# A stage moved into the attention's units, denominators divided on POOL, and the router folded into the output weights

## The chip, the cores and the metric

The kernel runs on one core of a Trainium2 chip. Its time is the device time of one execution in microseconds (us). Engines are named as in the profile: PE (TensorE, with PEld for its weight loads), ACT (ScalarE), DVE (VectorE), POOL (GpSimd) and SP, the queue that issues nearly all DMAs.

## The reference, cut to what matters

The input x is 8 x 1024 tokens of 256 numbers. One layer norm feeds two branches whose outputs are multiplied and added to x. The first branch is a causal attention with rotary positions over the whole width; the second is a block of causal attention (rotary per head) and a mixture of eight experts, each behind an RMS norm. Both attentions have 16 heads of 16.

```python
xn = _layernorm(x)
s = _L0_attn_ref(xn, Wq, Wk, Wv, Wo, bo)          # softmax(q k^T / 4) v, then @ Wo.T + bo
# _L0_ffn_ref:
h = xn + _mha(_rmsnorm(xn, g1), w_qkv, w_o)       # softmax(q k^T / 4) v, then @ w_o
y = h + _moe(_rmsnorm(h, g2), w_router, w1, w2)   # top 2 of 8 experts, 320 places for each
out = x + s * _silu(y)
```

In `_moe`, logits = rmsnorm(h) @ w_router, probs = softmax(logits), each token goes to its two best experts, each expert keeps its 320 highest gates, and its output is relu(x w1) w2 times the gate. `_rmsnorm(x, w)` is w * x / sqrt(mean(x*x) + eps).

## The kernel before, in words

The program is a row of blocks, each of which ends before the next begins. On every engine the order of work is written out by hand; semaphores join the engines.

1. `project` takes chunks of 512 tokens, in quarters of 128, as a pipeline over chunks. DVE makes the layer norm (`xn`) and the squares for the RMS norm, POOL raises the mean square to the power -0.5 (`rstd`, L273, and `rrms`, L278), ACT multiplies `xr` = `xn` x `rrms`, POOL adds the rotated `rx`. PE transposes `xn`, `rx` and `xr` (L443, six transposes a quarter), then multiplies queries and keys of the second branch (L455), the values of both (L462) and queries and keys of the first branch (L468). DVE rotates the second branch's q and k by head (L351 to L356). q and k are split into three bf16 parts and stored (`qk_scratch`), and v is stored with 16 more columns per head, a one and fifteen zeros (`v_scratch`).
2. `attend` runs 64 units (two attentions x 8 sequences x 4 groups of 4 heads; the MoE block's attention is the first 32). A unit is nine steps of four score tiles. In a step PE makes, for each of the four heads, a score tile in one of three banks of `st` (L667) and a part of the next unit's row maxima (`sm`, L626 and L644), and behind the second head the product with the values of the step two before (`acc`, L684). ACT takes the exponential of each score tile (L734), POOL masks the tiles on the diagonal (L792, steps 0, 1, 2, 7 and 8), DVE finds row maxima (L761, L768), and POOL splits them in three parts (L777 to L780). PE turns the parts into rows (L654), ACT copies the rows (L716), and SP moves them into the next unit's `qs` (L595). The outputs of a unit are copied by ACT (`yo`, L722) and stored by SP with their denominators, undivided (`y_scratch`, L589). SP waits in its queue order: per unit it waits for the last value product, loads the unit three ahead (L582, L584: 13 DMAs), stores, and then waits for the mask rows.
3. `block_mid` is the stage behind the first attention. Per chunk of 512 tokens it loads `y_scratch`, transposes it (L843), divides by the denominators on DVE (L872, L875), transposes back (L852), multiplies by w_o (L861), adds `xn` (L1037), makes the RMS norm (L1044, L975, L1057), stores z and the normed h, transposes h (L994) and multiplies by the router weights (L1002) to `logits`. The class `HeadsOut` holds the first half of this.
4. `route` finds the two experts of each token and each expert's 320 tokens; `experts` gathers the rows of `h_scratch`, runs the two matrices, and adds to `z_scratch`.
5. `finish` does for the second attention what `HeadsOut` did for the first, multiplies by silu(z) and adds x, in chunks of 512 tokens with two buffers.

## Time and profile before

| | |
|---|---|
| median of 3 runs | 3019.64 us (3016.38 to 3024.14) |
| the profiled execution | 3023.33 us, its span 3021.6 us |
| busy PE / DVE / ACT / POOL | 2648.0 / 2192.4 / 1650.8 / 735.8 us |
| mean granted TensorE clock | 0.928 of full |
| HBM | 217.77 MB read, 154.27 MB written |

The profile is one execution. A busy PE is not a PE at its peak: matmuls are pipelined and their ends are modelled, so the time of many is read from their starts. Idle time of an engine that isn't the bound costs nothing.

### The profile page before, as it was taken

To read this page: it belongs to the slowest core of one execution; us is meant where nothing else is said; L and a number is where in the kernel's file an instruction comes from. 1 tells how busy PE (TensorE), PEld (TensorE's weight loads), DVE (VectorE), ACT (ScalarE), POOL (GpSimd) and SP (SyncE) were. 2 spreads that over 40 slices of the span, in tenths; PEclk is the share of its full clock that TensorE was granted. 3 is DMA by queue.
4 is the path that set the end of the run, shared out by engine and by line. 5 is a ranking of instruction groups with operands and counts; after the bars stand their busy time and mean duration, and the time that the engine had idled before them with its cause. 6 is when DMAs were issued, how large, how long until landed. Compare 5 with 4: busy or idle time off the path is not lost. (4 is left out here: it accounts for less than half of the span.)

```text
span 3021.6 us, 50279 instructions
## 1 busy us (share of the span) xinstructions
PE 2648.0 (88%) x17882; PEld 1389.3 (46%) x17882; DVE 2192.4 (73%) x3458; ACT 1650.8 (55%) x3171; POOL 735.8 (24%) x912
## 2 busy tenths in 40 slices
PE   6999994899999999999999999999998891247877
PEld 4666661344444444444444444444443781135566
DVE  6988875677777777777777777777773676694155
ACT  3565550577777777777777777777777220001122
POOL 4555542112112112211211211211212010002523
PEclk9999995899999999999999999999999895556988
DMA  5888889366566566566566567556550881002587
GB/s 166 232 235 234 233 226 157 57 104 91 91 102 92 92 100 96 90 98 101 87 96 105 84 94 106 86 92 106 89 89 30 272 273 28 0 0 74 111 298 263
DMA packets 372129, 376.32 MB, mean 125 GB/s; under 512 B 44672, under 2 KB 292736, under 8 KB 371936
## 3 DMA queue, kind: packets, MB, share of 16 engines
q1 hardware_dynamic: 365552, 359.62, 58.0%
q0 software_dynamic: 6384, 14.11, 2.1%
q8 instruction: 123, 2.02, 0.3%
q14 instruction: 70, 0.57, 0.1%
HBM read 217.77 MB, written 154.27 MB: 123 GB/s over the span
## 5 line engine op out<-in xcount | busy, mean ns | idle before, releaser
L761 DVE TENSOR_REDUCE b_block_max<-b_sm 128x8 f32<-128x1024 f32 x1152 | 1356.9, 1219 | 408.1 <-PE b_sm L644 407.4
L734 ACT ACTIVATE b_probs<-b_st 128x512 f32<-128x512 f32 x2304 | 1239.2, 599 | 517.8 <-PE b_st L667 517.0
L626 PE MATMUL b_sm<-b_ks,b_qs 96*128 96x512 bf16 (+3 forms) x3072 | 886.5, 331 | 58.0 <-DVE b_block_max L761 32.2
L667 PE MATMUL b_st<-b_qs,b_ks 99*128 99x512 bf16 (+3 forms) x3072 | 878.7, 328 | 12.9 <-DMA b_qs<-b_mrows 9.8
L684 PE MATMUL b_acc<-b_probs,b_vv 128*32 128x512 f32 (+3 forms) x6144 | 614.7, 495 | 1.4 <-POOL b_probs L792 1.1
L792 POOL TENSOR_SCALAR_AFFINE_SELECT b_probs<-b_probs 128x1024 f32<-128x1024 f32 (+1 forms) x320 | 292.1, 913 | 1217.4 <-ACT b_probs L734 1217.4
L667 PEld LDWEIGHTS b_st<-b_qs,b_ks 99*128 99x128 bf16 x3072 | 278.8, 98 | 596.6 <-ACT b_probs L734 330.4
L626 PEld LDWEIGHTS b_sm<-b_ks,b_qs 96*128 96x128 bf16 x3072 | 299.5, 98 | 263.5 <-DVE b_block_max L761 68.2
L644 PE MATMUL b_sm<-b_mask,b_neg_ident 128*128 128x256 bf16 (+1 forms) x1280 | 325.7, 254 | 0.0
L684 PEld LDWEIGHTS b_acc<-b_probs,b_vv 128*32 128x32 f32 x6144 | 135.3, 108 | 161.4 <-issue 124.0
L644 PEld LDWEIGHTS b_sm<-b_mask,b_neg_ident 128*128 128x128 bf16 x1280 | 125.3, 98 | 70.1 <-issue 3.1
L1437 ACT ACTIVATE e_xet<-e_ps,e_g2c 128x320 f32<-128x320 f32 x16 | 7.6, 524 | 255.1 <-PE e_ps L1397 255.1
L468 PE MATMUL a_ps<-a_xt,a_w 128*128 128x512 f32 x256 | 122.0, 599 | 12.4 <-DVE a_main_rest L363 12.3
L455 PE MATMUL a_ps<-a_w,a_xt 128*128 128x512 f32 x256 | 122.7, 602 | 0.0
L462 PE MATMUL a_ps<-a_w,a_xt 128*128 128x256 f32 x512 | 121.3, 380 | 0.0
L462 PEld LDWEIGHTS a_ps<-a_w,a_xt 128*128 128x128 f32 x512 | 97.7, 191 | 41.1 <-issue 31.2
L1160 PE MATMUL d_ps<-d_hits,d_ones 128*128 128x24 f32 x30 | 9.3, 399 | 104.2 <-DVE d_hits L1239 104.2
L252 POOL TENSOR_TENSOR a_main_parts<-a_main_rest,a_main_parts 128x512 bf16<-128x512 f32 x64 | 74.3, 1161 | 78.2 <-ACT a_main_parts L389 78.2
L252 POOL TENSOR_TENSOR a_turned_parts<-a_turned_rest,a_turned_parts 128x512 bf16<-128x512 f32 x64 | 88.4, 1381 | 15.2 <-ACT a_turned_parts L389 15.2
L886 ACT COPY f_out_ynt<-f_ps 128x256 f32<-128x256 f32 x64 | 23.8, 372 | 122.6 <-PE f_ps L852 121.4
L886 ACT COPY c_out_ynt<-c_ps 128x256 f32<-128x256 f32 x64 | 23.8, 372 | 117.1 <-PE c_ps L852 117.1
L1367 POOL DMA_INDIRECT e_xe<-h_scratch,gather_row x24 | 23.1, 964 | 265.3 <-POOLq L1137 254.0
(184 smaller groups left out, 2752.0 us busy)
## 6 DMA issues: line engine op xcount, KB each, us to landing
b_qs<-qk_scratch SPq DMA_DIRECT2D x384, 128.0 KB, 6.7
b_ks<-qk_scratch SPq DMA_DIRECT2D x384, 128.0 KB, 7.2
v_scratch<-a_vst SPq DMA_DIRECT2D x128, 256.0 KB, 3.6
b_vv<-v_scratch SPq DMA_DIRECT2D x64, 512.0 KB, 10.7
y_scratch<-b_yo SPq DMA_DIRECT2D x64, 512.0 KB, 11.9
qk_scratch<-a_main_parts SPq DMA_DIRECT2D x128, 192.0 KB, 3.0
qk_scratch<-a_turned_parts SPq DMA_DIRECT2D x128, 192.0 KB, 3.3
c_out_yt<-y_scratch SPq DMA_DIRECT2D x16, 1024.0 KB, 7.1
```

The lines of the kernel that those rows point to most:

```text
L252: nc.gpsimd.tensor_tensor(out=parts[q % 2][:, 2, :], in0=rest[q % 2][:, :], in1=parts[q % 2][:, 1, :], op=ALU.subtract).then_inc(lo, 1)
L455: last = nc.tensor.matmul(ps[:, 4, :], xt[half][:, 2, k, tok], w2[:, k, 0:2 * E], start=(k == 0), stop=(k == KC - 1))
L462: last = nc.tensor.matmul(ps[:, 5, a * E:(a + 1) * E], xt[half][:, src, k, tok], w[:, k, 2 * E:3 * E], start=(k == 0), stop=(k == KC - 1))
L468: last = nc.tensor.matmul(ps[:, 6, :], w1[:, k, q * P:(q + 1) * P], xt[half][:, 1, k, :], start=(k == 0), stop=(k == KC - 1))
L626: return nc.tensor.matmul(out[:, col:col + n], qs[r][0:SROWS, h, t * P:(t + 1) * P], ks[r][0:SROWS, h, first:first + n], start=start, stop ...
L644: last = nc.tensor.matmul(diagonal, neg_ident[:, :], mask[:, 0:diagonal.shape[1], :], start=False, stop=True, skip_group_check=True)
L667: last = nc.tensor.matmul(st[:, uses % BANKS, col:col + w], ks[r][0:MASK_TERM, h, j * P:(j + 1) * P], qs[r][0:MASK_TERM, h, 512 * (half + ...
L684: last = nc.tensor.matmul(acc[VW * h:VW * (h + 1), 512 - w:512], vv[u % RING][:, j, VW * h:VW * (h + 1)], probs[(STEPS * u + of) % PBUFS][ ...
L734: nc.scalar.activation(probs[n % PBUFS][:, h, :], st[:, uses % BANKS, :], ACT.Exp).then_inc(st_read, 1)
L761: nc.vector.tensor_reduce(to, of, AX.X, ALU.max).then_inc(sm_read, 1)
L792: nc.gpsimd.affine_select(out=at, in_=at, compare_op=ALU.is_ge, fill=0.0, base=0, pattern=pattern, channel_multiplier=-1).then_inc(mask_do ...
L886: self.nc.scalar.copy(self.ynt[t % 2][:, :, :], self.ps[:, 2 + t % 2, 0:KC * P].rearrange("p (k t) -> p k t", k=KC)).then_inc(self.ynt_rea ...
```

## The change

- The values get 16 columns of ones behind each head, so `acc` holds each denominator 16 times, in rows under the head's 16 rows. SP moves the 16 rows of outputs and the 16 of denominators of each head from `yo` into two tiles for a pair of units, `pair_y` and `pair_den` (8 DMAs a unit). POOL raises the denominators to the power -1 (`invert`) and multiplies (`norm`), in four quarters of 256 columns, in steps 5 and 6 of the even unit that follows. The divided pair is stored already transposed (`yn_scratch`).
- `block_mid` and `HeadsOut` are gone. In units 6 to 37 of `attend`, steps 1 and 4, PE multiplies one tile of 128 divided outputs by `wo_routed`, 264 columns: w_o, and w_o @ (g2 x w_router). The result takes a bank of `st`. ACT copies it, POOL adds `xn` to the first 256 columns and the logits of `xn` to the last 8, ACT squares and sums z two steps after the product, and SP stores z twice (`z_scratch` and `h_scratch`, the latter no longer normed).
- `project` makes w_o @ (g2 x w_router) at its start and the logits of `xn` per quarter on PE. `xr` is gone: `rrms` is applied to q and k by DVE's products and to v by ACT's copy.
- `route` makes the RMS factor from the sums (POOL's power over 64 columns) and multiplies logits and gates by it.
- `finish` loads the divided outputs, half the bytes, with three buffers, and works on whole chunks.
- The loops of `project` and `finish` are unrolled.

```diff
+def route_output_weights():
+    dve.wait_ge(wo_flipped, 1)
+    nc.vector.tensor_copy(wo_t[:, :, :], ps[:, 2, :].rearrange("p (f e) -> p f e", f=KC)
+                          ).then_inc(wo_turned, 1)
+    dve.wait_ge(wo_done, 1)
+    nc.vector.tensor_copy(wo_routed[:, :, E:], ps[:, 3, 0:KC * EXPERTS]
+                          .rearrange("p (k n) -> p k n", k=KC)).then_inc(wo_turned, 1)
...
+dve.wait_ge(rsq, 2 * c + 2)
+scale = rrms[c % RRMS][:, t:t + 1]
+nc.vector.scalar_tensor_tensor(ra_v, qk, scale, cos, ALU.mult, ALU.mult)
+nc.vector.scalar_tensor_tensor(rb_v[:, :, 0::2], qk[:, :, 1::2], scale, sin[:, :, 0::2],
+                               ALU.mult, ALU.mult)
...
 def step(chunk, q):
-    if q == 3 and chunk(2):
-        _, half, c = chunk(2)
-        at_least(act, flipped, CT * (c - 1))
-        act.wait_ge(rsq, 2 * c + 2)
-        for t in range(CT):
-            last = nc.scalar.mul(xr[half][:, t, :], xn[half][:, t, :], rrms[:, t:t + 1])
-        last.then_inc(xr_ready, 1)
...
+v = ps[:, 5, :].rearrange("p (a h d) -> p a h d", a=2, d=HD)
+nc.scalar.activation(vst[half][:, 0, q, :, 0:HD], v[:, 0, :, :], ACT.Copy,
+                     scale=rrms[c % RRMS][:, q:q + 1])
+nc.scalar.copy(vst[half][:, 1, q, :, 0:HD], v[:, 1, :, :]).then_inc(v_read, 1)
+if q == CT - 1:
+    act.wait_ge(logits_done, c + 1)
+    nc.scalar.copy(x_logits[:, CT * c:CT * (c + 1), :],
+                   ps[:, 2, 0:CT * EXPERTS].rearrange("p (t n) -> p t n", n=EXPERTS)
+                   ).then_inc(logits_read, 1)
...
-pe.wait_ge(w_ready, KC + 2)
+pe.wait_ge(w_in, 16 * W_LOADS)
+for f in range(KC):
+    for k in range(KC):
+        last = nc.tensor.transpose(ps[:, 2, f * E + k * P:f * E + (k + 1) * P],
+                                   wo_routed[:, k, f * P:(f + 1) * P], ident[:, :])
+last.then_inc(wo_flipped, 1)
+pe.wait_ge(w_ready, 3 * KC + 2)
+pe.wait_ge(wo_turned, 1)
+for k in range(KC):
+    for f in range(KC):
+        last = nc.tensor.matmul(ps[:, 3, k * EXPERTS:(k + 1) * EXPERTS],
+                                wo_t[:, f, k * P:(k + 1) * P], wr[:, f, :],
+                                start=(f == 0), stop=(f == KC - 1))
+last.then_inc(wo_done, 1)
...
     pe.wait_ge(rx_ready, c + 1)
-    pe.wait_ge(xr_ready, c + 1)
 at_least(pe, xt_ready, CT * c + q - 1)
-for s, src in enumerate((xn[half], rx[half], xr[half])):
...
 at_least(pe, v_read, s)
-for a, (src, w) in enumerate(((2, w2), (0, w1))):
-    for k in range(KC):
-        last = nc.tensor.matmul(ps[:, 5, a * E:(a + 1) * E], xt[half][:, src, k, tok],
-                                w[:, k, 2 * E:3 * E], start=(k == 0), stop=(k == KC - 1))
+for k in range(KC):
+    last = nc.tensor.matmul(ps[:, 5, :], xt[half][:, 0, k, tok], wv[:, k, :],
+                            start=(k == 0), stop=(k == KC - 1))
 last.then_inc(v_done, 1)
+if q == 0:
+    pe.wait_ge(wo_turned, 1)
+    at_least(pe, logits_read, c)
+for k in range(KC):
+    last = nc.tensor.matmul(ps[:, 2, q * EXPERTS:(q + 1) * EXPERTS], xt[half][:, 0, k, tok],
+                            wr[:, k, :], start=(k == 0), stop=(k == KC - 1))
+if q == CT - 1:
...
+NORM_STEPS_AT = {5: (0, 1), 6: (2, 3)}
+MID_SLOTS = UB
+MID_UNIT = 6
+MID_TILES = {1: 0, 4: 1}
...
-def store(u):
+def move(u):
+    p = u // 2
     sp.wait_ge(y_ready, 2 * (u + 1))
-    sp.dma_start(y_d[u, :, :], yo[u % 2][:, :, :].rearrange("p b c -> p (b c)")
-                 ).then_inc(y_out[u % 2], 16)
+    at_least(sp, pair_out[p % 2], 16 * (p // 2))
+    for h in range(GH):
+        at = slice(64 * (u % 2) + HD * h, 64 * (u % 2) + HD * (h + 1))
+        for dst, row in ((pair_y, VW * h), (pair_den, VW * h + HD)):
+            sp.dma_start(dst[p % 2][at, :], yo[u % 2][row:row + HD, :, :]
+                         .rearrange("p b c -> p (b c)")).then_inc(y_moved[u % 2], 16)
+def store(p):
+    sp.wait_ge(normed, 4 * (p + 1))
+    sp.dma_start(yn_d[p, :, :], pair_y[p % 2][:, :]).then_inc(pair_out[p % 2], 16)
...
+def load_mid(slot):
+    b, at = slot // GROUPS, slice(2 * P * (slot % GROUPS), 2 * P * (slot % GROUPS + 1))
+    for k in range(KC):
+        p = KC * b + k
+        sp.wait_ge(pair_out[p % 2], 16 * (p // 2 + 1))
+    if slot >= 2:
+        sp.wait_ge(st_read, mid_uses(slot - 2, 1) + 1)
+        sp.wait_ge(z_ready, 2 * (slot - 1))
+    sp.dma_start(yt[slot % 2][:, :, :], yn_d[KC * b:KC * (b + 1), :, at].rearrange("k p t -> p k t")
+                 ).then_inc(yt_in[slot % 2], 16)
+    sp.dma_start(xn[slot % 2][:, :, :], xn_d[mid_rows(slot), :].rearrange("(t p) e -> p t e", p=P)
+                 ).then_inc(yt_in[slot % 2], 16)
+def store_mid(slot):
+    sp.wait_ge(z_ready, 2 * (slot + 1))
+    for to in (z_d, h_d):
+        sp.dma_start(to[mid_rows(slot), 0:E].rearrange("(t p) e -> p t e", p=P),
+                     z[slot % 2][:, :, 0:E]).then_inc(z_out[slot % 2], 16)
 def rows(u):
     sp.wait_ge(st_read, row_uses(u) + 1)
...
+        store(u // 2 - 1)
     if u:
-        sp.wait_ge(pv_done, STEPS * u)
+        move(u - 1)
         if u + RING - 1 < UNITS:
+            sp.wait_ge(pv_done, STEPS * u)
             load(u + RING - 1)
-        store(u - 1)
+    if mid_slot(u + 1) is not None:
+        load_mid(mid_slot(u + 1))
     if u + 1 < UNITS:
         rows(u + 1)
-store(UNITS - 1)
+    if mid_slot(u) is not None:
+        store_mid(mid_slot(u))
+store(UNITS // 2 - 1)
+sp.wait_ge(dump_out, 16)
...
+def mid(slot, tile):
+    uses = mid_uses(slot, tile)
+    pe.wait_ge(st_read, uses - BANKS + 1)
+    if tile == 0:
+        pe.wait_ge(yt_in[slot % 2], 32 * (slot // 2 + 1))
+    for k in range(KC):
+        last = nc.tensor.matmul(st[:, uses % BANKS, 0:OW], yt[slot % 2][:, k, tile * P:(tile + 1) * P],
+                                wo_routed[:, k, :], start=(k == 0), stop=(k == KC - 1))
+    last.then_inc(st_ready, 1)
...
+    uses = mid_uses(slot, tile)
+    act.wait_ge(st_ready, uses + 1)
+    if tile == 0 and slot >= 2:
+        act.wait_ge(z_out[slot % 2], 32 * (slot // 2))
+        act.wait_ge(logits_ready, 2 * (slot - 1))
+        act.wait_ge(ssq_ready, 2 * (slot - 1))
+    nc.scalar.copy(z[slot % 2][:, tile, :], st[:, uses % BANKS, 0:OW]).then_inc(st_read, 1)
+def square(slot, tile):
+    t = 2 * slot + tile
+    act.wait_ge(z_ready, t + 1)
+    at_least(act, ssq_ready, t - 1)
+    nc.scalar.activation(junk[t % 2][:, :], z[slot % 2][:, tile, 0:E], ACT.Square,
+                         accum_out=ssq[:, t:t + 1]).then_inc(ssq_ready, 1)
...
+def invert(p, q):
+    at = slice(T // 4 * q, T // 4 * (q + 1))
+    if q == 0:
+        for n in range(2):
+            pool.wait_ge(y_moved[n], 16 * 2 * GH * (p + 1))
+    nc.gpsimd.tensor_tensor(out=pair_den[p % 2][:, at], in0=pair_den[p % 2][:, at], in1=minus_one[:, :],
+                            op=ALU.pow).then_inc(inverted, 1)
+def norm(p, q):
+    at = slice(T // 4 * q, T // 4 * (q + 1))
+    pool.wait_ge(inverted, 4 * p + q + 1)
+    nc.gpsimd.tensor_tensor(out=pair_y[p % 2][:, at], in0=pair_y[p % 2][:, at],
+                            in1=pair_den[p % 2][:, at], op=ALU.mult).then_inc(normed, 1)
+def norms(p, s):
+    for q in NORM_STEPS_AT[s]:
+        invert(p, q)
+    for q in NORM_STEPS_AT[s]:
+        norm(p, q)
+def mid(slot, tile):
+    t = 2 * slot + tile
+    pool.wait_ge(st_read, mid_uses(slot, tile) + 1)
+    nc.gpsimd.tensor_tensor(out=logits[:, :, t], in0=z[slot % 2][:, tile, E:],
+                            in1=x_logits[:, t, :], op=ALU.add).then_inc(logits_ready, 1)
+    nc.gpsimd.tensor_tensor(out=z[slot % 2][:, tile, 0:E], in0=z[slot % 2][:, tile, 0:E],
+                            in1=xn[slot % 2][:, tile, :], op=ALU.add).then_inc(z_ready, 1)
 def diagonal(u, s):
     pool.wait_ge(st_read, score_uses(u, s, GH - 1) + 1)
...
+    nc.gpsimd.tensor_tensor(out=rrms[:, :], in0=ms[:, :], in1=neghalf[:, :], op=ALU.pow).then_inc(rsq, 1)
 @block.scalar
...
+chain(v.tensor_tensor(full(logits), full(logits), over_experts(rrms[:, :]), ALU.mult))
 chain(v.tensor_reduce(top[:, :], logits[:, :, :].rearrange("p e t -> p t e"), AX.X, ALU.max))
...
+b, half, r = c // 2, c % 2, c % BUFS
+pair = KC * (B + b)
+at_least(sp, projected, CT * (c - BUFS + 1))
+sp.dma_start(yn[r][:, :, :], yn_d[pair:pair + KC, :, half * CH:(half + 1) * CH]
+             .rearrange("k p t -> p k t")).then_inc(yn_in[r], 16)
+at_least(sp, g_ready, c - BUFS + 1)
+sp.dma_start(z[r][:, :, :], z_d[rows(c), :].rearrange("(t p) e -> p t e", p=P)).then_inc(z_in[r], 16)
+at_least(sp, res_ready, c - BUFS + 1)
+sp.dma_start(xin[r][:, :, :], x[rows(c), :].rearrange("(t p) e -> p t e", p=P)).then_inc(x_in[r], 16)
```

## Rows read from the trace of the kernel before

**Rows 1.** The page's part 2: busy tenths in 40 slices
```profile
PE   6999994899999999999999999999998891247877
...
DMA  5888889366566566566566567556550881002587
```

**Rows 2.** Windows: length; busy PE, PEld, DVE, ACT, POOL; PE clock, DMA share, GB/s
```profile
0.00:478.60 478.60, 412.44 (x1664) 263.78 (x1664) 375.09 (x788) 251.54 (x449) 247.18 (x201) 0.97 0.80 219
478.60:2341.40 1862.80, 1796.15 (x13632) 768.62 (x13632) 1404.86 (x1667) 1295.17 (x2496) 364.21 (x580) 0.98 0.60 92
2341.40:2509.60 168.20, 148.60 (x1024) 133.64 (x1024) 111.41 (x416) 41.55 (x96) 17.74 (x19) 0.93 0.77 254
...
2868.70:3021.60 152.90, 115.09 (x640) 99.14 (x640) 87.70 (x256) 40.41 (x81) 46.53 (x64) 0.86 0.82 278
560.00:2260.00 1700.00, 1671.49 (x12846) 722.28 (x12844) 1317.31 (x1566) 1221.12 (x2355) 328.86 (x541) 1.00 0.62 95
```

**Rows 3.** Waits, 560 to 2260 us: who waited for whom, total, times, longest
```profile
ACT b_probs L734 <- PE b_st L667: 479.8, 546, 1.5
...
PE b_sm L626 <- DVE b_block_max L761: 28.5, 60, 0.7
```

**Rows 4.** The chain of waits, last stage: start, length, what
```profile
2883.96 0.86 PE f_ps L861 x4
...
2885.26 0.22 PE f_ps L852 x2
```

**Rows 5.** ScalarE's groups of instructions: busy, mean ns of one, idle before
```profile
L734 ACT ACTIVATE b_probs<-b_st 128x512 f32<-128x512 f32 x2304 | 1239.2, 599 | 517.8 <-PE b_st L667 517.0 <-issue 0.5
...
L886 ACT COPY c_out_ynt<-c_ps 128x256 f32<-128x256 f32 x64 | 23.8, 372 | 117.1 <-PE c_ps L852 117.1
```

**Rows 6.** POOL's groups of instructions by shape
```profile
L1542 POOL TENSOR_TENSOR f_res<-f_s,f_x 128x256 f32<-128x256 f32 x64 | 46.5, 728 | 108.9 <-DVE f_s L1582 108.9
...
L975 POOL TENSOR_TENSOR c_rrms<-c_ms,c_neghalf 128x4 f32<-128x4 f32 x16 | 16.1, 1009 | 141.3 <-DVE c_ms L1049 141.3
L778 POOL TENSOR_TENSOR b_rest<-b_top,b_mparts 128x32 f32<-128x32 f32 x64 | 15.7, 245 | 5.4
```

**Rows 7.** Timeline of POOL, one unit of the attention
```profile
1411.97 0.64 POOL L792 TENSOR_SCALAR_AFFINE_SELECT b_probs<-b_probs 128x512 f32<-128x512 f32 x1 [10.02 <-ACT b_probs L734]
...
1418.07 0.64 POOL L792 TENSOR_SCALAR_AFFINE_SELECT b_probs<-b_probs 128x512 f32<-128x512 f32 x1 [1.92 <-ACT b_probs L734]
...
1429.88 0.24 POOL L780 TENSOR_TENSOR b_mparts<-b_rest,b_mparts 128x32 bf16<-128x32 f32 x1
1440.14 0.63 POOL L792 TENSOR_SCALAR_AFFINE_SELECT b_probs<-b_probs 128x512 f32<-128x512 f32 x1 [10.01 <-ACT b_probs L734]
```

**Rows 8.** Timeline of SP's DMA issues in the same unit
```profile
1419.69 0.33 SPq L582 DMA_DIRECT2D b_qs<-qk_scratch  x1
...
1425.22 0.43 SPq L584 DMA_DIRECT2D b_vv<-v_scratch  x1
...
1435.14 2.51 SPq L595 DMA_DIRECT2D b_qs<-b_mrows  x3
```

**Rows 9.** DMA issues: KB of one, median us to landing
```profile
f_out_yt<-y_scratch SPq DMA_DIRECT2D x16, 1024.0 KB, 8.1
...
b_qs<-b_mrows SPq DMA_DIRECT2D x192, 8.0 KB, 2.3
```

**Rows 10.** Timeline at the attention's end
```profile
2337.77 0.58 ACT L722 COPY b_yo<-b_acc 128x512 f32<-128x512 f32 x1 [2.36 <-PE b_acc L684]
```

**Rows 11.** Timeline, end of the middle stage
```profile
2498.06 1.95 PE L1002 MATMUL c_ps<-c_wr,c_ht 128*128 128x8 f32 x16 [0.49 <-ACT c_ht L1020]
```

**Rows 12.** The page's part 5: two of PE's groups
```profile
L684 PE MATMUL b_acc<-b_probs,b_vv 128*32 128x512 f32 (+3 forms) x6144 | 614.7, 495 | 1.4 <-POOL b_probs L792 1.1
...
L468 PE MATMUL a_ps<-a_xt,a_w 128*128 128x512 f32 x256 | 122.0, 599 | 12.4 <-DVE a_main_rest L363 12.3
```

**Rows 13.** ScalarE's groups again, one load of tables
```profile
L398 ACT ACT_TABLE_LOAD x1 | 1.3, 1283 | 16.8 <-POOL a_rrms L278 16.8
```

More of the change, by code:

```diff
@@ L46 @@
 BIG = 3e38
-def apart(engine, sem, value, passed):
-    engine.wait_ge(sem, value)
-    engine.sem_inc(passed, 1)
 def looped(engine, count, body):
@@ L67, in at_least, with over_quarters @@
         engine.wait_ge(sem, value)
-def over_quarters(engine, step, first, loop_end, end):
+def over_quarters(step, first, end):
     def turn(b):
@@ L79, in chunk @@
                 bb, hh = b + (half + d) // 2, (half + d) % 2
-                return (bb, hh, 2 * bb + hh) if not isinstance(b, int) or 0 <= bb < B else None
+                return (bb, hh, 2 * bb + hh) if 0 <= bb < B else None
             for q in range(4):
                 step(chunk, q)
-    for b in range(first, 1):
-        turn(b)
-    with engine.Fori(1, loop_end) as b:
-        turn(b)
-    for b in range(loop_end, end):
+    for b in range(first, end):
         turn(b)
@@ L177, in chunk_rows, with run @@
             return bass.ds(b * T + half * CH, CH)
-        def run(engine, step):
-            over_quarters(engine, step, -1, B - 2, B + 1)
+        def run(step):
+            over_quarters(step, -1, B + 1)
         with nc.Block() as block:
@@ L226, in step @@
                         store_parts(at[0], at[1], p, 0, turned_lo, turned_parts, turned_out)
-                run(sp, step)
+                run(step)
                 for half in range(2):
@@ L281, in step @@
                             load(chunk(4)[0], chunk(4)[1])
-                run(pool, step)
+                run(step)
             @block.vector
@@ L480, in step @@
                         last.then_inc(turned_done, 1)
-                run(pe, step)
+                run(step)
 RING = 4
@@ L524, with mid_slot, count_score_banks, mid_uses @@
 ROW_STEP, ROW_AFTER = 6, 1
+NORM_STEPS_AT = {5: (0, 1), 6: (2, 3)}
+MID_SLOTS = UB
+MID_UNIT = 6
+MID_TILES = {1: 0, 4: 1}
+OW = E + EXPERTS
+def mid_slot(u):
+    return u - MID_UNIT if 0 <= u - MID_UNIT < MID_SLOTS else None
+def count_score_banks():
+    order = [("row", 0)]
+    for n in range(ALL_STEPS):
+        u, s = divmod(n, STEPS)
+        for h in range(GH):
+            order.append(("score", u, s, h))
+            if h == ROW_AFTER:
+                if s == ROW_STEP and u + 1 < UNITS:
+                    order.append(("row", u + 1))
+                if s in MID_TILES and mid_slot(u) is not None:
+                    order.append(("mid", mid_slot(u), MID_TILES[s]))
+    return {use: n for n, use in enumerate(order)}
+SCORE_BANK_USE = count_score_banks()
 def score_uses(u, s, h):
-    past = (s, h) > (ROW_STEP, ROW_AFTER) and u < UNITS - 1
-    return 1 + (GH * STEPS + 1) * u + GH * s + h + past
+    return SCORE_BANK_USE["score", u, s, h]
 def row_uses(u):
-    return score_uses(u - 1, ROW_STEP, ROW_AFTER) + 1 if u else 0
-def attend(nc, identity, causal_mask, qk_d, v_d, y_d):
+    return SCORE_BANK_USE["row", u]
+def mid_uses(slot, tile):
+    return SCORE_BANK_USE["mid", slot, tile]
+def attend(nc, identity, causal_mask, qk_d, v_d, yn_d, xn_d, z_d, h_d, wo_routed, x_logits, logits, ssq):
     with ExitStack() as ctx:
@@ L1523, in _ @@
-                for half in range(2):
-                    heads.load(sp, 0, half)
-                    load(z, z_d, z_in, 0, half)
-                    load(xin, x, x_in, 0, half)
-                over_out_quarters(sp, step)
-                for half in range(2):
-                    sp.wait_ge(out_out[half], 16 * B)
+                sp.dma_start(wo[:, :, :], w_out_t.rearrange("(k p) n -> p k n", p=P)).then_inc(w_in, 16)
+                sp.dma_start(bo[:, :], bo_rows.broadcast_to((P, E))).then_inc(w_in, 16)
@@ new lines, in _ @@
+                for c in range(BUFS):
+                    load(c)
+                for c in range(CHUNKS):
+                    sp.wait_ge(res_ready, c + 1)
+                    sp.dma_start(out[rows(c), :].rearrange("(t p) e -> p t e", p=P), res[c % BUFS][:, :, :]
+                                 ).then_inc(out_out[c % BUFS], 16)
+                    if c + BUFS < CHUNKS:
+                        load(c + BUFS)
+                for n in range(BUFS):
+                    sp.wait_ge(out_out[n], 16 * len(range(n, CHUNKS, BUFS)))
@@ new lines, in _ @@
+            @block.tensor
+            def _(pe):
+                pe.wait_ge(w_in, 32)
+                for c in range(CHUNKS):
+                    pe.wait_ge(yn_in[c % BUFS], 16 * (c // BUFS + 1))
+                    at_least(pe, taken, c - 1)
+                    for t in range(CT):
+                        for k in range(KC):
+                            last = nc.tensor.matmul(ps[:, CT * (c % 2) + t, 0:E], yn[c % BUFS][:, k, t * P:(t + 1) * P],
+                                                    wo[:, k, :], start=(k == 0), stop=(k == KC - 1))
+                        last.then_inc(projected, 1)
```

494 lines of the change are left out of this document (152 added, 342 removed).

## The prediction

> **What bounds the kernel now.** I read the page first. TensorE stands at nine tenths or more through all the slices of the attention; the DMA engines stand at eight to nine tenths in the first, the middle and the last stage, and at five to seven in the attention [rows 1]. The page's chain of waits reaches back only into the last stage, so I cut the span at the first instruction of each block of the program and asked for the busy times between the cuts [rows 2]: projection 478.6 us, attention 1862.8, the stage behind the first attention 168.2, last stage 152.9; routing and experts, 359 us from 2509.6 to 2868.7, hardly change. In the steady part of the attention (560 to 2260 us) PE is busy 1671.5 of 1700 us. The waits of that stretch agree: ScalarE sits waiting for PE's score tiles for 479.8 us, and PE waits 28.5 us for VectorE, once in each of 60 units [rows 3]. So in the attention a microsecond of PE work is a microsecond of time, while ScalarE (1221 us busy), VectorE (1317) and POOL (329) have room. In the last stage the DMA engines set the time: 278 GB/s at a share of 0.82, PE busy 115 of 153 us [rows 2].
>
> **The change, part by part.**
>
> *The middle stage goes.* 168.2 us leave the span [rows 2]. What it did comes back elsewhere.
>
> *In the attention, PE.* Each of 64 tiles of 128 tokens now has its output projection there: two fp32 matmuls, 264 columns wide. The chain of waits shows one such pair, 256 wide, at 0.86 us [rows 4]; by columns 264/256 x 0.86 = 0.89 us. 64 x 0.89 = +57 us, nothing of it hidden, since PE is the bound. The tile in step 4 gives VectorE time to catch up just where PE now waits for it: 28.5/60 = 0.475 us a unit, in 32 units 15 us; I credit half, -8 (bounds 0 and -15).
>
> *In the attention, ScalarE.* Per tile one copy of 264 columns (0.37 us by the 256-wide copy [rows 5]) and one square of 256 columns, priced by the widest neighbour, an exponential of 512 columns, at no more than 0.60 [rows 5]. Twice in a unit that is under 2 us of some 8 us that ScalarE idles in a unit (479.8/60). PE hides it; without that cover it would be 64 us.
>
> *In the attention, POOL.* Per tile an add of 256 columns, 0.73 us, and one of 8 columns, at most 0.24 (32 columns) [rows 6]. Per pair of units there are four powers of 256 columns and four products (0.73 each). The room for them: in a unit POOL ends the split of the row maxima at 1430.12 and starts the next masking at 1440.14, 10.0 us; that masking is not needed at once, because the value product of a step is issued two steps later: the masking of step 7 ends at 1412.6, and PE comes to its product in the middle of the next unit's step 0, whose own masking starts at 1418.07, so some 3.3 us later by my estimate [rows 7]. A tile's PE time adds 0.9 us and a tile's adds take 1.0, so four powers of p us fit without harm while 4p + 2.9 < 13.2, or p < 2.6; above it every microsecond of p costs 4 us in each of 32 pairs, 128 us.
>
> *The price of p.* No row shows a power of 256 columns. The power of 4 columns takes 1.01 us, a subtraction of 32 takes 0.24, an addition of 256 takes 0.73 [rows 6]. Lower bound: 0.73. Upper bound: everything in the small power is paid by the column, 1.01/4 x 256 = 64.6 us. The two ends are far apart, and four columns can't separate a price of the instruction from one of the column. I take 1.01 + 0.73 = 1.74 us: the small power whole as a fixed price, and the columns at the price that they have in the addition, because the other rows of this engine differ in the fixed part and lie close together by the column (subtraction and addition: (728-245)/224 = 2.2 ns), while 250 ns a column would stand a hundredfold apart. Then 4 x 1.74 + 2.9 = 9.9 us, inside the 13.2, and the time is hidden. The rows speak only weakly here, so this price has a rival of its own.
> On the page of the Trainium skill "GPSIMD Engine Reference", section "Performance versus the Vector engine", the work of this engine is a loop per element, limited by about three operations a cycle once there are three or more; by that rule a power, which is many operations, pays by the column. The row of 4 columns neither shows nor excludes it; by the rule the sum ends where rival A does.
>
> *In the attention, queues.* SP gets per unit eight moves (yo to pair_y and pair_den) in front of the 13 loads, then two loads and two stores, and a store per pair; the whole-unit store goes. An issue takes 0.47 us start to start [rows 8], so the mask rows, issued 15 us behind the loads' start (1435.14 and 1419.69), still find SP free after 8 x 0.47 + 13 x 0.47 + 1 = 11 us. The added traffic is moves 0.5 MB (the old store's size), tile loads and stores 1.0 MB a unit, beside a DMA share of 0.62. The rows land in 2.3 us [rows 9] and have some 6 us to spare. I cost this at 0.
>
> *End of the attention.* From the end of the last copy (2338.35 [rows 10]) to the cut at 2341.4 [rows 2] the last store takes 3.1 us. Now: eight issues 3.8, landing 2.3 [rows 9], four powers and products 9.9, a store 3: 19, so +16.
>
> *Projection.* PE per quarter: two transposes of xr go, at 0.22 us for two of this size [rows 4]; four passes of router logits come, 16 of them in 1.95 us, so 0.49 [rows 11]. +0.27 x 64 = 17; half of PE's wait of 12.3 us for a_main_rest [rows 12] takes in some of it: +11 (bounds +5, +17). ScalarE loses the xr products, VectorE's products become fused ones of the same width (no row; between the same time and a half more, I take the same: VectorE has room here, 375 us busy against PE's 412 [rows 2]). The start: five more loads (2.4 us) ahead of VectorE's first scaling, then, before the first rope, four transposes (0.4), eight router passes (1.0), two VectorE copies (of 512 columns, 0.7, from ScalarE's 0.37 for 256 [rows 5], and of 16) and the hand-overs between them, on a PE whose clock is still low: some 5 us by estimate, +7.
>
> *Routing.* One product of 512 columns more; the new power of 64 columns runs beside the load of constants. +2 (by the column price of rival A up to 16).
>
> *Last stage.* Per chunk of 512 tokens the load of y is 1024 KB [rows 9], and z, x and the store are 512 x 256 fp32 numbers, 512 KB, each; the normalised outputs halve the first: 2.0 MB for 2.5. PE loses transposes, VectorE and POOL work on whole chunks. 16 chunks x 2.1 MB (2048 KB) = 33.6 MB at 278 GB/s [rows 2] are 121 us; with the first load's landing of about 4 us exposed I take 125, -28 (bounds -40, if three buffers raise the rate, and -10, if the chain of a chunk sets the pace).
>
> Sum: -168 + 57 - 8 + 16 + 11 + 7 + 2 - 28 = -111 us. The profiled execution took 3023.3 us (its span of 3021.6 and 1.7 around it), 3.7 above the median of 3019.6. 3023.3 - 111 = 2912 for such an execution, 2909 by the median; I say **2910**. Its own range, by the bounds above: 2875 to 2950.
>
> **Rivals.**
> *A, the power is paid by the column* (ends slower). At p = 2.6 + 111/128 = 3.5 us (13 ns a column) the gain is gone. At 8 us (an eighth of the full column price) the time is 2910 + 128 x 5.4 = 3600; at 64.6 us some 10,800. For it: the same 1.01 us at 4 columns is four times a subtraction of 32. Against: nothing else on this engine costs more than 2.3 ns a column.
> *B, the squares swap ScalarE's tables.* Nothing like a square runs between exponentials now; a load of tables took 1.28 us [rows 13]. If each square needs one before and one after, 64 x 2.6 = 164 us fall on ScalarE, of which 8/9 = 0.9 us a step is idle: 64 x 1.7 = 109 us reach PE, and the time is about 3020, no change. Against: copies, casts and the exponential follow each other in the attention, and the only load ahead of them is that one, at the first activation of all.
> The page "ScalarE: Activation LUTs" of the Trainium skill, section "Table sets: the hidden batching unit", has such a load whenever the set changes, and cheap functions in every set; the trace agrees for copies, and no run here shows a square.
> *C, the mask rows come late* behind the added traffic: each us late costs 63 us, and from 1.8 us on the kernel is slower. Against: the 6 us to spare.
>
> **Chances.** Forecast 0.67; A 0.25; B 0.05; C 0.03. The range: 2865 to 3080; it takes in the forecast's own range, B, C and the mild part of A (p up to 4 us), and leaves out 0.18 of A and some 0.02 below. About 0.3% (9 us) is what a measurement here can tell. Faster 0.68; within 0.3% 0.05 (most of B); slower 0.27 (A, half of C).
>
> **What would show it.** The row of the 128x256 power: under 2.6 us, step right; else A, and then PE's waits for POOL's masking, now 1.1 us in all [rows 12], would hold the loss. Copies in the attention from st (264 wide) near 0.38 us; no table loads there. PE still at nine tenths; the attention about 64 us longer, the projection 18, the last stage near 125. What would make it wrong most: the power.

## The result, and the profile after

The changed kernel takes 8035.78 us (median of 4 runs, 8031.47 to 8041.34) where the kernel before takes 3018.17 beside it: a ratio of 2.6594, interval 2.6542 to 2.6646. The forecast was 2910, its range 2865 to 3080: wrong in sign and by far. The profiled execution has a span of 8039.4 us and a mean granted clock of 0.657.

Cut into projection, attention, routing with the experts, and last stage, as in [rows 2], the span gives these rows (length; busy PE, PEld, DVE, ACT, POOL; PE clock, DMA share, GB/s). The last cut lies 3.4 us ahead of the first instruction of its block, so that stage is 105.0:

```profile
0.00:484.80 484.80, 426.17 (x1548) 233.82 (x1548) 377.49 (x794) 225.15 (x465) 243.35 (x200) 0.98 0.79 217
484.80:7567.30 7082.50, 2020.27 (x13888) 851.07 (x13888) 1415.97 (x1667) 1356.00 (x2688) 5779.70 (x966) 0.63 0.20 31
7567.30:7931.00 363.70, 176.31 (x922) 124.16 (x922) 214.90 (x333) 22.23 (x49) 70.88 (x50) 0.63 0.17 40
7931.00:8039.40 108.40, 67.69 (x256) 53.27 (x256) 39.35 (x32) 18.21 (x17) 37.59 (x16) 0.85 0.92 314
```

The whole loss is in the second line: the attention grew from 1862.8 us to 7082.5, and POOL is busy in 5779.7 of them. Before, it was busy 364.2 [rows 2]. Two rows from the groups of instructions of POOL say with what: the power that was never seen at this width, and the one of the routing.

```profile
L939 POOL TENSOR_TENSOR b_pair_den<-b_pair_den,b_minus_one 128x256 f32<-128x256 f32 x128 | 5275.9, 41232 | 8.7 <-DMA b_pair_den<-b_yo 8.7
...
L1078 POOL TENSOR_TENSOR d_rrms<-d_ms,d_neghalf 128x64 f32<-128x64 f32 x1 | 10.5, 10542 | 0.2 <-DVE d_ms L1127 0.2
```

One power of 256 columns takes 41.23 us, not 1.74. POOL's timeline shows a pair of units: two powers of a step are 82.44 us, and the masking of step 7 comes behind all four (start, length, what).

```profile
2163.58 82.44 POOL L939 TENSOR_TENSOR b_pair_den<-b_pair_den,b_minus_one 128x256 f32<-128x256 f32 x2
2245.99 1.41 POOL L945 TENSOR_TENSOR b_pair_y<-b_pair_y,b_pair_den 128x256 f32<-128x256 f32 x2
...
2248.20 82.44 POOL L939 TENSOR_TENSOR b_pair_den<-b_pair_den,b_minus_one 128x256 f32<-128x256 f32 x2
2330.61 1.41 POOL L945 TENSOR_TENSOR b_pair_y<-b_pair_y,b_pair_den 128x256 f32<-128x256 f32 x2
2331.97 1.70 POOL L971 TENSOR_SCALAR_AFFINE_SELECT b_probs<-b_probs 128x512 f32<-128x512 f32 x2
```

And PE's waits, in the attention (who waited for whom; total, times, longest):

```profile
PE b_acc L803 <- POOL b_probs L971: 3508.1, 32, 158.5
PE b_st L786 <- ACT b_probs L881: 1224.7, 27, 76.7
PE b_st L786 <- DMA b_qs<-b_mrows: 116.5, 45, 10.3
```

The first line, 1.1 us before [rows 12], is the value product that waits for the masking queued behind the powers, once in each of the 31 units that have powers (the 32nd wait is of 1.1 us). In 15 of these units the wait is some 152 us. In the other 16, which also hold tiles of the moved stage, it comes in two halves of some 76 us, and the first half is in the second line: there ScalarE waits in turn, since its square of step 6 needs POOL's sum of tile 1, which stands between the first two powers and the last two. The third line has nothing to do with POOL. It is rival C, at work beside rival A and hidden by it in the total.

### The profile page after: what moved, and what is told of

Read it like the earlier page. It is cut to its first block and busy times, and to the rows that moved or that the text cites. A ratio compares the mean times of both kernels' runs of the same rounds, so it can differ in the third digit from the quotient of the medians.

```text
span 8039.4 us, 45873 instructions
## 1 busy us (share of the span) xinstructions
PE 2690.4 (33%) x16614; PEld 1262.3 (16%) x16614; DVE 2047.7 (25%) x2826; ACT 1621.6 (20%) x3219; POOL 6131.5 (76%) x1231
## 5 line engine op out<-in xcount | busy, mean ns | idle before, releaser
L939 POOL TENSOR_TENSOR b_pair_den<-b_pair_den,b_minus_one 128x256 f32<-128x256 f32 x128 | 5275.9, 41232 | 8.7 <-DMA b_pair_den<-b_yo 8.7
L803 PE MATMUL b_acc<-b_probs,b_vv 128*32 128x512 f32 (+3 forms) x6144 | 669.9, 533 | 3508.4 <-POOL b_probs L971 3508.1
L786 PE MATMUL b_st<-b_qs,b_ks 99*128 99x512 bf16 (+3 forms) x3072 | 936.0, 348 | 1341.4 <-ACT b_probs L881 1224.7
L745 PE MATMUL b_sm<-b_ks,b_qs 96*128 96x512 bf16 (+3 forms) x3072 | 940.3, 350 | 42.9 <-DMA b_ks<-qk_scratch 25.3
L868 ACT ACTIVATE b_junk<-b_z 128x256 f32<-128x256 f32 x64 | 26.4, 413 | 1239.9 <-POOL b_z L959 1239.9
L763 PEld LDWEIGHTS b_sm<-b_mask,b_neg_ident 128*128 128x128 bf16 x1280 | 132.5, 104 | 77.7 <-issue 11.9
L483 PE MATMUL a_ps<-a_wv,a_xt 128*128 128x512 f32 x256 | 120.5, 593 | 0.0
```

Of the source, the lines that this page charges most:

```text
L483: last = nc.tensor.matmul(ps[:, 5, :], xt[half][:, 0, k, tok], wv[:, k, :], start=(k == 0), stop=(k == KC - 1))
L745: return nc.tensor.matmul(out[:, col:col + n], qs[r][0:SROWS, h, t * P:(t + 1) * P], ks[r][0:SROWS, h, first:first + n], start=start, stop ...
L763: last = nc.tensor.matmul(diagonal, neg_ident[:, :], mask[:, 0:diagonal.shape[1], :], start=False, stop=True, skip_group_check=True)
L786: last = nc.tensor.matmul(st[:, uses % BANKS, col:col + w], ks[r][0:MASK_TERM, h, j * P:(j + 1) * P], qs[r][0:MASK_TERM, h, 512 * (half + ...
L803: last = nc.tensor.matmul(acc[VW * h:VW * (h + 1), 512 - w:512], vv[u % RING][:, j, VW * h:VW * (h + 1)], probs[(STEPS * u + of) % PBUFS][ ...
L939: nc.gpsimd.tensor_tensor(out=pair_den[p % 2][:, at], in0=pair_den[p % 2][:, at], in1=minus_one[:, :], op=ALU.pow).then_inc(inverted, 1)
```

## The experiments

**What a power costs.** The kernel before, with one block ahead of it in which POOL does nothing but these, one after another (the code is shortened; `a` holds the base 3.7, `e1` and `e2` the exponents):

```
for cols in (4, 8, 16, 32, 64, 128, 256, 512):
    one(P, cols, a, e1, ALU.pow)       # base 3.7, exponent -1
for cols in (4, 16, 64, 256):
    one(P, cols, a, e2, ALU.pow)       # exponent -0.5
one(64, 256, a, e1, ALU.pow); one(16, 256, a, e1, ALU.pow)
one(P, 256, ones, e1, ALU.pow); one(P, 256, a, ones, ALU.pow)
for cols in (4, 16, 64, 256, 512):
    one(P, cols, a, e1, ALU.mult)
```

> The kernel before, with a block of its own ahead of the projection in which POOL does one operation after another on 128 partitions: powers with exponent -1 on 4 to 512 columns, with exponent -0.5 on 4 to 256, powers on 64 and on 16 partitions, of the base 1, with the exponent +1, and products of the same widths; VectorE takes three reciprocals of 64, 256 and 512 columns. Theory 1 (the column pays): the two rows of the changed kernel (10.54 us at 64 columns, 41.23 at 256) lie on a line of 0.37 + 0.16 us a column, and every power lies on it: 1.0 us at 4, 5.5 at 32, 20.8 at 128, 82 at 512, whatever base and exponent; a product of 256 stays at 0.73. Theory 2 (the values or the form of the operands pay): the slow row came of these denominators or of an exponent of -1; then exponent -0.5, exponent +1 or base 1 stand off the line by a factor of two or more. The reciprocals, by the line through 0.26 us at 16 columns and 0.55 at 64, about 1.7 us at 256. If fewer partitions make it proportionally cheaper, the price is one of elements; else of columns.

The groups of that block by shape (count | busy us, mean ns of one). A group of x2 or x3 holds one product beside its powers:

```profile
L1607 POOL TENSOR_TENSOR s_out<-s_a,s_e 128x512 f32<-128x512 f32 x2 | 83.4, 41700 | 0.2
L1607 POOL TENSOR_TENSOR s_out<-s_ones,s_e 128x256 f32<-128x256 f32 x1 | 41.2, 41232 | 0.1
L1607 POOL TENSOR_TENSOR s_out<-s_a,s_ones 128x256 f32<-128x256 f32 x1 | 41.2, 41232 | 0.1
L1607 POOL TENSOR_TENSOR s_out<-s_a,s_e 16x256 f32<-16x256 f32 x1 | 41.2, 41217 | 0.1
L1607 POOL TENSOR_TENSOR s_out<-s_a,s_e 128x128 f32<-128x128 f32 x1 | 20.8, 20780 | 0.1
L1607 POOL TENSOR_TENSOR s_out<-s_a,s_e 128x32 f32<-128x32 f32 x1 | 5.4, 5426 | 0.1
L1626 DVE RECIPROCAL s_vout<-s_a 128x256 f32<-128x256 f32 x1 | 1.7, 1695 | 0.0
L1626 DVE RECIPROCAL s_vout<-s_a 128x64 f32<-128x64 f32 x1 | 0.6, 552 | 2.9 <-POOL s_ones L1600 2.9
```

From 32 to 128 columns the price rises by (20.78 - 5.43)/96 = 0.160 us a column, and the line goes on to 256 (41.23 us), with about 0.3 us fixed. Base, exponent and the number of partitions (16 or 128) change nothing. Theory 1 holds: the power pays by the column, that is, by the numbers that each partition holds. VectorE's reciprocal of the same tile takes 1.70 us, a 24th.

**The power alone.** To the kernel before, on a tile that nobody reads, at the changed kernel's places:

```
 if s in DIAGONAL: diagonal(u, s)
+if s in EXTRA_AT and u % 2 == 0 and u >= 2:      # {5: (0, 1), 6: (2, 3)}
+    for q in EXTRA_AT[s]: extra_power(u // 2 - 1, q)
```

> The kernel before, with nothing added but four powers of 128x256 on POOL in every second unit (of a tile of its own that nobody reads), at the places where the changed kernel has them. Theory 1: POOL has 13.2 us of room there by the prediction, so each pair costs 165 - 13 = 152 us, 31 of them 4700, and PE at the lower clock some 100 to 200 more: 7750 to 7950, nearly the whole loss of the change without any of its other parts. Rival (the power is slow only beside the change's other work, its moves and loads): below 5000.

7820.85 us against 3017.66 for the kernel before: +4803 with no other part of the change. In the stretch from 700 to 7000 us PE's longest wait is for the same masking, in 30 units:

```profile
PE b_acc L690 <- POOL b_probs L798: 4564.6, 30, 152.2
```

Theory 1 holds: the power by itself makes 4803 of the 5018.

**POOL's room.** The same with 32 columns, to see how much POOL could do there unnoticed:

> The kernel before with the four powers of a pair of units added on POOL, on 32 columns each (5.43 us by the line measured). It asks for POOL's room. By the prediction 13.2 us of the 21.7 are free (that kernel has none of the other POOL work of the change): 31 pairs x 8.5 = 264, 3280. By what 256 columns cost there (4803 us = 31 x 155, of 165): a room of 10 us, 31 x 11.7 = 363, 3380. With no room at all 31 x 21.7 = 673, 3690.

3391.4 against 3022.4, +369 in 31 pairs. PE's longest wait from 560 us on, and the attention's window:

```profile
PE b_acc L690 <- POOL b_probs L798: 281.4, 31, 12.9
```

```profile
478.60:2710.00 2231.40, 1884.49 (x13608) 792.88 (x13608) 1407.35 (x1667) 1301.09 (x2494) 1033.39 (x705) 0.91 0.50 77
```

PE waits 281.4/31 = 9.1 us a pair of the 21.7 that the powers take, so 12.6 are free: nearly the 13.2 of the prediction. But PE is also busy 1884 us where it was 1796 [rows 2]: the granted clock is 0.91 over the attention where it was 0.98, since it falls to its lower level behind such waits. 281 + 88 = 369 is the whole loss. A wait of PE costs about a third more than its length here. The time is near the 3380 that was expected for a room of 10 us, but that is chance: the room is larger, and the slower clock makes up the difference.

**The change without the power.** One word is changed, `op=ALU.pow` to `op=ALU.mult`, so the division is left out.

> The changed kernel with the power replaced by a product of the same shape (denominators times -1), so that the division is left out and nothing else. Theory 1 (the power alone was mis-sized and the rest of the sum stands): with the stages already measured (projection +6, routing +8, last stage -48 in place of +18, +2, -28) and the attention as forecast (+65) the time is 2880, in any case 2865 to 2920. Rival (the rest of the change hurts the attention as well: the mask rows were late in 42 units of the changed kernel by 2.4 us each, 102 us in all, and would be late without the slow power too): some 60 units by 2.4 us, 145 more, about 3025.

3121.66 us, a ratio of 1.0329 to the kernel before (1.03 to 1.0358). So the power is not the whole loss: the change would have been slower even at no price for it. Theory 1 falls as put, and the rival, with 3025, names the right wait but is nearly 100 us short. The longest of PE's waits in the attention, and the attention's window:

```profile
PE b_st L786 <- DMA b_qs<-b_mrows: 170.9, 61, 11.3
```

```profile
485.60:2647.60 2162.00, 1936.33 (x13888) 826.56 (x13888) 1413.00 (x1667) 1348.44 (x2688) 597.10 (x967) 0.94 0.66 103
```

The DMA issues (count, KB each, median us to landing):

```profile
b_qs<-b_mrows SPq DMA_DIRECT2D x192, 8.0 KB, 8.8
```

PE's timeline at the seam of two units, and two windows there, of just before the wait and of soon after it:

```profile
1452.01 0.22 PE L763 MATMUL b_sm<-b_mask,b_neg_ident 128*128 128x128 bf16 x1
1455.31 0.39 PE L786 MATMUL b_st<-b_qs,b_ks 99*128 99x512 bf16 x1 [3.09 <-DMA b_qs<-b_mrows]
1455.54 0.38 PE L745 MATMUL b_sm<-b_ks,b_qs 96*128 96x512 bf16 x1
...
1457.92 0.61 PE L786 MATMUL b_st<-b_qs,b_ks 99*128 99x512 bf16 x1
1458.32 0.63 PE L745 MATMUL b_sm<-b_ks,b_qs 96*128 96x512 bf16 x1
```

```profile
1444.00:1452.00 8.00, 8.00 (x57) 3.13 (x57) 6.16 (x6) 5.64 (x13) 2.29 (x4) 1.00 1.13 153
1456.40:1460.00 3.60, 3.60 (x17) 1.23 (x17) 1.23 (x1) 1.66 (x3) 0.00 (x0) 0.56 0.03 13
```

The mask rows land in 8.8 us where they took 2.3 [rows 9], and PE stands at the first score of 61 units. Behind the wait its matmuls take 0.61 us in place of 0.38, and the granted clock is 0.56 where it was 1.00: most of that stretch at the lower level, 1.2 GHz. SP's timeline gives the reason. The first move of that unit, the first of its thirteen loads, the first of its two tile loads, and the rows:

```profile
1430.27 0.53 SPq L671 DMA_DIRECT2D b_pair_y<-b_yo  x1
...
1435.74 0.58 SPq L658 DMA_DIRECT2D b_qs<-qk_scratch  x1
...
1442.12 0.46 SPq L689 DMA_DIRECT2D b_yt<-yn_scratch  x1
...
1444.63 2.09 SPq L703 DMA_DIRECT2D b_qs<-b_mrows  x3
```

Before, the loads started 15 us ahead of the rows; now 9, with half a megabyte more (the tile loads) directly ahead. SP is free when the rows are ready, as predicted. It is their landing that queues.

The Trainium skill says ("DMA: Bandwidth & Descriptors", section "Queues, rings and completion order") that on each DMA engine the descriptors of an issuer's ring are consumed in ring order, though DMAs need not complete in the order of issue. The 8.8 us agree with the first half; no run here asks about the second.

**SP's order.** Without the power again, a unit's loads are issued ahead of its moves; then also the tile loads ahead of all (the diff is the second run's; the first leaves load_mid where it was):

```
+if mid_slot(u + 1) is not None:
+    load_mid(mid_slot(u + 1))
 if u:
-    move(u - 1)
     if u + RING - 1 < UNITS:
         sp.wait_ge(pv_done, STEPS * u)
         load(u + RING - 1)
+    move(u - 1)
-if mid_slot(u + 1) is not None:
-    load_mid(mid_slot(u + 1))
```

> The changed kernel without the power (a product in its place, so the division is left out), and the eight moves of a unit issued behind its thirteen loads instead of ahead of them. Without the power it took 3122, its PE waited 171 us for the mask rows in 61 units, and the rows landed in 8.8 us where they took 2.3 before. Theory 1 (the rows queue behind the data of the loads, which the moves push 5.5 us towards them): the loads start 5.5 us earlier, the waits of 2.1 us in the units without a tile of the moved stage vanish, those of 3.1 us in the 32 units with one (its two loads are still issued just ahead of the rows) stay in part: 3122 less some 100, about 3020. Theory 2 (it is the added volume, wherever it is issued): no change, 3110 to 3125.

> As the run before, and the two loads of the moved stage's tiles issued ahead of all others of the unit. Theory 1 (queue position): the mask rows land in 2 to 4 us again, the waits of 171 us go, and with them the stretches in which PE's granted clock falls behind a wait (PE is busy 1936 us in the attention where 1796 + 57 = 1853 were forecast): 3122 - 171 - 80 = 2870, with some waits left up to 2910. Theory 2 (volume): no better than 3110.

3102.03 and 3092.27 us (ratios 1.0269 and 1.0233, intervals 1.0248 to 1.029 and 1.0216 to 1.025). Both theories miss. PE's waits for the rows are gone (21 us in 14; 12.9 in one), yet the time hardly falls. In the second run, POOL's waits, then PE's:

```profile
POOL b_pair_den L939 <- DMA b_pair_den<-b_yo: 337.0, 31, 12.4
```

```profile
PE b_st L786 <- ACT b_probs L881: 105.9, 28, 7.7
PE b_acc L803 <- POOL b_probs L971: 47.5, 15, 4.1
```

And its DMA issues:

```profile
b_pair_den<-b_yo SPq DMA_DIRECT2D x256, 64.0 KB, 10.6
...
b_qs<-b_mrows SPq DMA_DIRECT2D x192, 8.0 KB, 4.8
```

Now the moves stand behind the loads and land in 10.6 us in place of 2.4, and POOL, which works in order, waits 11 us a pair for them at step 5, in front of its sum and its masking. The wait has been handed on: by POOL's late sum to ScalarE, by its late masking to PE, and PE stands 105.9 and 47.5 us for the two.

**The division on VectorE.** `nc.vector.reciprocal` of 256 columns takes the place of the power, and POOL keeps the products: first in the changed kernel's order, then with SP's new order and the four reciprocals of a pair spread over two units.

> The changed kernel with the denominators inverted by VectorE's reciprocal, one of 256 columns behind each of four row-maximum reductions of every second unit; POOL keeps the products. Theory 1: four reciprocals of about 1.7 us are 7 us in a pair of units in which VectorE idles some 12; each delays the next reduction by up to 1.7 us, and PE waits for a part of that, at most 4 x 1.2 us in 32 pairs (150 us), likely a third: 2880 + 0 to 60. The rival of the mask rows adds 145 here too: above 3000.

> The full computation: denominators inverted by VectorE's reciprocal (1.73 us each), the four of a pair spread over two units, five or six reductions apart, the products of POOL and the store of a pair correspondingly later, the moved stage two units later, and SP's order as in the run before. Theory 1: nopow's 2870 to 2910 plus little for VectorE (PE waited 110 us for it when the four came one behind the other, 0.86 us at a time; spread out, a delay of 1.7 us meets VectorE's slack of some 0.4 us a reduction in part): 2890 to 2960, faster than both kernels. Theory 2 (volume): above 3100.

3145.57 us (1.0416, 1.0395 to 1.0436) and 3076.32 (1.0185, 1.0166 to 1.0204). The first misses theory 1 and fits the rival: PE waits 87 us for the rows and 110 for VectorE. The second misses the 2890 to 2960 of theory 1 and stays below the 3100 of theory 2: VectorE stands 117.9 us, in 31 pairs, for the moves, as POOL did, and PE waits 146.3 for it.

**Everything late enough.** The first inversion of a pair comes some 28 us behind the unit's start, when the moves have landed. This was run without a division (POOL multiplies by -1 at the later steps), with one, and the latter with two buffers in the last stage (`BUFS = 2`). The cut shows the run with a division against the spread one.

```
-INVERT_AT = {(0, 5): 0, (0, 10): 1, (0, 15): 2, (1, 2): 3}    # (unit odd, reduction): quarter
+INVERT_AT = {(0, 13): 0, (0, 17): 1, (1, 3): 2, (1, 7): 3}
```

> As the run before without any division: POOL multiplies by -1 where the power stood, at the later steps. By theory 1 2870 to 2900; the difference from the run before is the price of the reciprocals on VectorE, 0 to 40 us. By theory 2 above 3000.

> The full computation as in the spread run, with the first inversion of a pair 4.5 steps later and the others after it, so that nobody waits for the moves: issued behind the loads they land in 10.7 us, about 28 us behind the unit's start, and in the spread run VectorE stood 118 us waiting for them (PE 146 us for VectorE), in the run with SP's order alone POOL 337 us (PE 155 us for POOL and ScalarE). Theory 1 (the loss without the power is nothing but an in-order engine or PE waiting for a transfer that stands behind the loads): with neither the rows nor the moves waited for, the attention is PE's 1853 us, the 67 that it idled before and an end of 16, about 1936; 3022 - 168 + 7 + 73 + 9 - 46 = 2897, with up to 40 for VectorE's reciprocals: 2890 to 2940. Theory 2 (the added work or volume itself costs more than PE's 57 us): above 3000.

> The full computation with late inversion, and two buffers for each load of the last stage in place of three. The stage took 105 us at 314 GB/s where 125 at 278 were forecast. If the third buffer raises the rate, it falls back towards 278 GB/s: +10 to +20 against the run with three. If the rate comes of whole-chunk transfers and of PE no longer transposing, within 5 us of it.

Without a division 2882.9 us (0.954, 0.9521 to 0.956), as expected: all the added work and traffic but the division is there, and hardly any engine waits for it (PE 14.3 us for the rows, in 8 waits), so it was the order and not the volume. Its attention and last stage:

```profile
486.20:2407.90 1921.70, 1850.89 (x13888) 814.56 (x13888) 1407.55 (x1667) 1337.90 (x2688) 601.79 (x967) 0.98 0.75 116
...
2775.70:2881.50 105.80, 65.89 (x256) 52.39 (x256) 39.58 (x32) 18.20 (x17) 37.64 (x16) 0.87 0.95 321
```

With the reciprocals 3014.65 (0.9974, 0.9964 to 0.9984), 132 more, far over my 0 to 40. By its number alone this run would fit theory 2 (above 3000); the run without a division, with the same volume, rules that out. PE's longest wait in the attention, and a stretch of VectorE's timeline:

```profile
PE b_sm L746 <- DVE b_block_max L920: 121.1, 145, 1.9
```

```profile
1634.54 2.35 DVE L920 TENSOR_REDUCE b_block_max<-b_sm 128x8 f32<-128x1024 f32 x2 [0.72 <-PE b_sm L764]
...
1645.70 1.74 DVE L902 RECIPROCAL b_pair_den<-b_pair_den 128x256 f32<-128x256 f32 x1
1647.36 3.42 DVE L920 TENSOR_REDUCE b_block_max<-b_sm 128x8 f32<-128x1024 f32 x3
```

In a plain step VectorE idles 0.72 us. A reciprocal of 1.74 leaves it 1.0 late, and PE waits some 0.8 us each time (121.1/145), with the slower clock behind it: it is busy 1882 us in the attention for 1851.

Two buffers in the last stage, against the same run with three, cost 40 us: 3054.85 (1.0112, 1.0094 to 1.0129), at least twice what I expected. The stage with three and with two:

```profile
2908.50:3015.60 107.10, 66.46 (x256) 52.55 (x256) 39.35 (x32) 18.20 (x17) 37.60 (x16) 0.88 0.94 317
```

```profile
2907.40:3057.10 149.70, 76.01 (x256) 59.88 (x256) 39.39 (x32) 18.18 (x17) 37.47 (x16) 0.74 0.72 227
```

**A reciprocal that fits.** Each reciprocal is cut into four of 64 columns, one behind every second reduction. There are three buffers for the pairs (`pair_y` too), and the products and the store come later:

```
...
+INVERT_AT = [(4, g) for g in (13, 15)] + [(5, g) for g in range(1, 17, 2)] + [(6, g) for g in range(1, 13, 2)]
...
-MID_UNIT = 8
+MID_UNIT = 9
...
-pair_den = [sb(f"pair_den{r}", [P, T]) for r in range(2)]
+pair_den = [sb(f"pair_den{r}", [P, T]) for r in range(3)]
```

> The full computation as in the late run, each reciprocal of 256 columns (1.73 us) cut into four of 64 (0.55 us by the row measured), one behind every second row-maximum reduction over two units; three buffers for the pairs, products and store later by as much. Without any division the same order took 2883, with four reciprocals of 256 columns 3015: PE waited 121 us for VectorE, 145 times, some 0.8 us behind each reciprocal, where VectorE idles 0.72 us in a step of the attention. Theory 1 (a reciprocal costs PE what it takes beyond that idle time): 0.55 us fits into 0.72, so most of the 132 us come back: 2885 to 2925. Theory 2 (PE pays for VectorE's whole added time): 16 x 0.55 = 8.8 us a pair in place of 6.9, 3040 to 3060.

2880.86 us, 0.954 of the kernel before (0.952 to 0.956). This is a little below the 2885 to 2925 of theory 1. The full computation is faster than both kernels, and as fast as without a division. PE's wait for VectorE, and the group of the reciprocals:

```profile
PE b_sm L749 <- DVE b_block_max L923: 16.5, 38, 0.7
```

```profile
L905 DVE RECIPROCAL b_pair_den<-b_pair_den 128x64 f32<-128x64 f32 (+1 forms) x500 | 272.8, 550 | 33.6 <-DMA b_pair_den<-b_yo 33.6
```

VectorE's added work rose from 222 us (128 reciprocals at 1.74) to 273, and the time fell by 134 us. The third buffer was not tried alone, but the run with whole reciprocals had hardly a wait that it could have taken away: VectorE stood for the moves once, 36.1 us, and PE for the rows once, 11.9.

## Why the prediction was wrong, step by step

*The price of p: the step that failed.* It took 1.74 us between the bounds 0.73 and 64.6; 41.23 was measured. The upper bound came from the right model, the price by the column; its 64.6 was too high mainly because some 0.3 us of the 1.01 at four columns is fixed. I took the fixed price since other operations of POOL cost 2 to 3 ns a column, but they say nothing of what a power costs. Rival A, at 0.25, was the case. Its formula, 128 us for each us of p above 2.6, gives 2910 + 128 x 38.6 = 7851; measured 8036. By the run of 32 columns, POOL's room was right (12.6 for 13.2) and the price of a wait was not: the clock behind it adds a third. The page "GPSIMD Engine Reference" of the Trainium skill, section "Performance versus the Vector engine", has the rule (a loop per element, three operations a cycle) that stood for A. The sweep agrees in its form, the price by the column. With one weak row for it, the step had no ground for chances of nearly 3 to 1.

*Queues: the second step that failed.* "6 us to spare", rival C at 0.03, cost "at 0". Without the power it was 171 us of waits and, with the clock behind them, 2162 us of attention for 1922 in late order: 240 us, more than the whole gain. I reckoned when SP is free to issue and took the landing (2.3 us) from a trace in which the loads stood 15 us ahead of the rows. The moves ahead of the loads push 2 MB of loads against them, and the landing takes 8.8. The 6 us themselves rested on no row: in the unit of [rows 8] the last of the three row issues starts at 1436.33 and PE's first score of the next unit at 1442.58, so with a landing of 2.3 there were 4. C alone, as the run without the power shows, makes the change slower than the kernel before.

*The rest of the sum* has the right sign in every term; its total is 29 us short, most of it in the last stage. (The bounds given add up to 2885 to 2942, not quite the 2875 to 2950 of the text.) By the run in late order:

| term | forecast | measured |
|---|---|---|
| middle stage | -168 | -168.2, gone |
| attention (+57, -8, +16) | +65 | +58.9 (1921.7 for 1862.8) |
| projection | +18 | +7.6 (486.2 for 478.6) |
| routing (and experts) | +2 | +8.7 (367.8 for 359.1) |
| last stage | -28 | -47.1 (105.8 for 152.9) |
| sum | -111 | -140 |

Projection: PE grew by 14.1 us (426.5 for 412.4; +17 before idle time is taken off) but idles less, 59.7 us for 66.2. Routing: the power of 64 columns, 10.5 us by the line, is waited for by the logits (VectorE stands 7.2 us), inside the bound of 16 "by rival A". Last stage: the size was off, and its reason. The forecast took less volume at the old rate. With two buffers the stage takes 149.7, so less volume and whole chunks with two buffers gave 3 us, and the third buffer 43, by raising the rate from 227 to 317 GB/s.

*What was to show it.* Copies from st take 0.380 us (0.37 to 0.38 forecast). The squares, 64 of 0.413 us, load no table in the attention, so rival B is out. The page "ScalarE: Activation LUTs" of the Trainium skill, section "Table sets: the hidden batching unit", lets cheap functions stand in every set, though it does not name the square there. The trace agrees for a square beside an exponential.

*Why 2883 was not reached by moving one thing.* Each engine here works in order, and each repair moved the wait: the rows' to POOL's moves, POOL's to VectorE, VectorE's to PE. It ended when every consumer came later than its transfer and each added piece was shorter than the idle gap that it was put into.

*The changed kernel's 8036 against 7851 by the formula.* The 185 us can be found in its trace, counted after the fact; no run tells the parts from one another. PE is busy 2020 us in the attention, where it is 1851 in late order (169 more), and it waits 117 us for the rows, where it waited 10 before. Against that, the waits behind the powers come to some 55 less than the formula, and the other stages to 26 less than forecast. In sum that is some 195. The powers behind the last unit, 165 us, are the formula's 32nd pair and no extra.

## What to carry to other kernels

An operation that no row shows at its width is to be measured by itself at two widths before anything is built on it; where that can't be done, two prices that the rows can't tell apart are to be carried side by side. A small transfer waits for what stands ahead of it in its queue (8.8 us for 2.3 here), so a DMA that is put in front moves what comes behind it, and room is counted from landing, not from issue. Work put on an engine beside a tight rhythm is cut to the engine's idle gap (0.72 us here): 16 pieces of 0.55 us for each pair of units were free, 4 of 1.74 cost 132 us in all.
